# Scan decays kept in two PSUM banks, scanned tile by tile, with four banks for the other products

## What was changed

The decays no longer go to SBUF. Each tile's decays (128x512) are written to one of two PSUM banks, and the scan of that tile reads them there: 64 scans of 512 columns in a turn instead of 32 of 1024, each starting from 0.0, without the zeroed columns. ScalarE makes the decays of two tiles in each step as before, but they are those of the next step, not of the one after it, since a bank is free once the scan two tiles back is done. The two banks come from `pt`, which now has four. The semaphore `scanned` counts tiles instead of halves.

```diff
+RING_A = 2
-        m_dA = sb("m_dA", [P, NB, L])
-        pt = Products(sem, "pt", bank[0:6],
+        pt = Products(sem, "pt", bank[0:4],
-        ph = Products(sem, "ph", bank[6:8],
+        ph = Products(sem, "ph", bank[4:6],
+        decay_bank = bank[8 - RING_A:]
-            nc.gpsimd.memset(m_dA[:, :, 0:1], 0.0).then_inc(dA_zero, 1)
...
             def scan(seq, n, q):
-                at = (seq * N + n) * 2
-                rows = slice(q * HALF, (q + 1) * HALF)
-                dve.wait_ge(dA_done, at + q + 1)
-                dve.wait_ge(dBx_done, at + q + 1)
-                h, a, b = (v[:, rows, :].rearrange("p j t -> p (j t)") for v in (m_h[n % 2], m_dA, m_dBx))
-                nc.vector.tensor_tensor_scan(h, a, b, 0.0, ALU.mult, ALU.add).then_inc(scanned, 1)
+                dve.wait_ge(dBx_done, (seq * N + n) * 2 + q + 1)
+                for j in range(q * HALF, (q + 1) * HALF):
+                    k = n * NB + j
+                    dve.wait_ge(dA_done, seq * N * NB + k + 1)
+                    nc.vector.tensor_tensor_scan(m_h[n % 2][:, j, :], decay_bank[k % RING_A][:, :], m_dBx[:, j, :], 0.0,
+                                                 ALU.mult, ALU.add).then_inc(scanned, 1)
...
-            def decays(seq, r, n, q, first):
-                if not first:
-                    act.wait_ge(scanned, (seq * N + n - 1) * 2 + q + 1)
+            def decay(seq, r, k, first):
+                if k >= RING_A:
+                    act.wait_ge(scanned, seq * N * NB + k - RING_A + 1)
+                elif not first:
+                    before = max(v for v in range(N * NB) if v % RING_A == k)
+                    act.wait_ge(scanned, (seq - 1) * N * NB + before + 1)
+                n, j = k // NB, k % NB
                 if n == 0:
-                    act.wait_ge(dt_done, 2 * seq + q + 1)
-                for j in range(q * HALF, (q + 1) * HALF):
-                    last = nc.scalar.activation(m_dA[:, j, 1:], m_dt[r][:, j, 1:], ACT.Exp, scale=A[:, j, n:n + 1])
-                last.then_inc(dA_done, 1)
+                    act.wait_ge(dt_done, 2 * seq + j // HALF + 1)
+                nc.scalar.activation(decay_bank[k % RING_A][:, :], m_dt[r][:, j, :], ACT.Exp, scale=A[:, j, n:n + 1])\
+                    .then_inc(dA_done, 1)
...
-                        if n + 1 < N:
-                            if s:
-                                decays(t - 2, r, n + 1, q, False)
-                        elif b:
-                            decays(t - 1, 1 - r, 0, q, not s)
                         at = 2 * n + q
+                        if s:
+                            for k in range(2 * at + RING_A, min(2 * at + RING_A + 2, N * NB)):
+                                decay(t - 2, r, k, False)
+                        if b and at == 2 * N - 1:
+                            for k in range(RING_A):
+                                decay(t - 1, 1 - r, k, not s)
```

More of the change, by code:

```diff
@@ L795, in mixtures_and_scan @@
         dtx = sb("dtx", [P, NB, L])
-        m_dA = sb("m_dA", [P, NB, L])
-        picks_f = m_dA[64:64 + 3 * E0, 0:2, :].rearrange("p a (b n) -> p (a b) n", n=P)
         m_dBx = sb("m_dBx", [P, NB, L])
+        picks_f = m_dBx[64:64 + 3 * E0, 0:2, :].rearrange("p a (b n) -> p (a b) n", n=P)
         m_h = [sb(f"m_h{r}", [P, NB, L]) for r in range(2)]
@@ L872, in mixtures_and_scan @@
         dt_done = sem("dt_done")
-        dA_zero = sem("dA_zero")
         dtx_done = sem("dtx_done")
@@ L1091, in inputs @@
                 if not first:
-                    pool.wait_ge(scanned, (seq * N + n - 1) * 2 + q + 1)
+                    pool.wait_ge(scanned, (seq * N + n - 1) * NB + (q + 1) * HALF)
                 part = slice(q * HALF, (q + 1) * HALF)
@@ L1481, in _ @@
             act.wait_ge(pad_set, 1)
-            act.wait_ge(dA_zero, 1)
             def normalise(n, seq):
@@ L1800, in state @@
             def state(seq, n, i):
-                pe.wait_ge(scanned, (seq * N + n) * 2 + 2)
+                pe.wait_ge(scanned, (seq * N + n + 1) * NB)
                 pe.wait_ge(ph.free("h", n, i), ph.before(seq, "h", n, i))
```

## The program it belongs to

```python
dt = softplus(dt_r @ W_dt + b_dt)                     # (b, l, di)
A = -exp(A_log)                                       # (di, n)
dA = exp(einsum('bld,dn->bldn', dt, A))               # the decays
dBx = einsum('bld,bln->bldn', dt, Bm) * xs[..., None]
def step(h, inp):
    dA_t, dBx_t, C_t = inp
    h = dA_t * h + dBx_t
    return h, einsum('bdn,bn->bd', h, C_t)
h0 = zeros((b, di, n))
```

## Where the time went without the edit

| what | value |
|---|---|
| time before, median of 3 runs (lowest, highest) | 5111.15 us (5110.52, 5114.61) |
| the profiled execution: its time, its span | 5108.34 us, 5106.5 us |
| VectorE (DVE) busy over the span | 3480.9 us, 68% |
| TensorE (PE) | 4055.2 us, 79% |
| ScalarE (ACT) | 2546.6 us, 50% |
| GpSimd (POOL) | 2333.7 us, 46% |
| busy between 2500 and 2700 us: PE, DVE, ACT, POOL | 166.66, 184.48, 114.88, 124.54 of 200 us |
| scans from 1500 to 3900 us | 394 |

### Profiler output for the unedited kernel

One profiled execution on the slowest core, in us unless ns is written; L12 is line 12 of the kernel. 1 busy time (PEld: TensorE's weight loads), 2 busy tenths in 40 slices (PEclk: granted clock), 3 DMA queues, 4 the chain that ended last, 5 costly groups with the idle time before them and its releaser, 6 DMA issues. The chain is left out here.

```text
span 5106.5 us, 67305 instructions
## 1 busy us (share of the span) xinstructions
PE 4055.2 (79%) x21846; PEld 2794.0 (55%) x21846; DVE 3480.9 (68%) x4538; ACT 2546.6 (50%) x3418; POOL 2333.7 (46%) x1334
## 2 busy tenths in 40 slices
PE   3999999688888888888888888888887654599960
PEld 2766666345555555555555555555554433488850
DVE  4444444234999998998998998999999987100013
ACT  1777677324655654654654655655655332133310
POOL 1000000003557557567566566566576575433337
PEclk7999999898888898898988988988988666799985
DMA  2455557821211211121121122122111110666645
GB/s 89 105 159 168 162 169 202 254 57 48 66 48 56 61 59 49 51 72 51 52 68 55 50 64 59 50 63 60 52 60 39 32 35 24 230 231 234 234 154 153
DMA packets 342712, 500.98 MB, mean 98 GB/s; under 512 B 32202, under 2 KB 218827, under 8 KB 331867
## 3 DMA queue, kind: packets, MB, share of 16 engines
q1 hardware_dynamic: 314794, 375.60, 24.6%
q0 software_dynamic: 27568, 120.96, 7.1%
HBM read 390.86 MB, written 115.04 MB: 99 GB/s over the span
## 5 line engine op out<-in xcount | busy, mean ns | idle before, releaser
L1094 POOL TENSOR_TENSOR m_dBx<-dtx,m_B 128x1024 f32<-128x1024 f32 x512 | 1219.2, 2385 | 1081.5 <-DVE m_h L1358 1075.1
L1358 DVE TENSOR_TENSOR_SCAN m_h<-m_dA,m_dBx 128x1024 f32<-128x1024 f32 x512 | 1475.3, 2882 | 80.9 <-POOL m_dBx L1094 80.3
L1567 ACT ACTIVATE m_dA<-m_dt,A 128x511 f32<-128x511 f32 x1024 | 682.4, 713 | 1269.9 <-DVE m_h L1358 1268.5
L1804 PE MATMUL bank<-ident,m_h 128*128 128x128 f32 x4096 | 680.2, 312 | 519.9 <-DVE m_acc L1370 478.0
L1804 PEld LDWEIGHTS bank<-ident,m_h 128*128 128x128 f32 x4096 | 534.4, 160 | 765.9 <-DVE m_acc L1370 309.5
L1370 DVE SCALAR_TENSOR_TENSOR m_acc<-bank,m_CT,m_acc 128x512 f32<-128x512 f32 x960 | 663.8, 731 | 76.3 <-PE bank L1804 75.9
L1698 PE MATMUL bank<-f_xT,gu_w 128*128 128x512 f32 x1280 | 652.5, 659 | 3.3 <-issue 2.5
L1698 PEld LDWEIGHTS bank<-f_xT,gu_w 128*128 128x128 f32 x1280 | 263.1, 217 | 288.5 <-issue 288.5
L595 PE MATMUL t_bank<-t_T,t_V 128*16 128x128 f32 (+3 forms) x6144 | 398.0, 279 | 0.0
L2191 DVE TENSOR_TENSOR e_y<-e_bank,e_w 128x512 f32<-128x512 f32 x72 | 49.8, 691 | 492.6 <-PE e_bank L2256 492.6
L1047 POOL MEMSET half<- 128x4 f32 x1 | 0.1, 101 | 837.6 <-issue 837.6
(11 more groups left out here) (221 smaller groups left out, 6230.1 us busy)
## 6 DMA issues: line engine op xcount, KB each, us to landing
m_B<-b_rows SPq DMA_DIRECT2D x256, 256.0 KB, 3.3
t_T<-pad_coefficients SPq DMA_DIRECT2D x192, 304.0 KB, 3.6
gu_w<-in_gu_w SPq DMA_DIRECT2D x160, 256.0 KB, 3.8
convolved<-t_result SPq DMA_DIRECT2D x96, 256.0 KB, 2.4
t_conv<-convolved SPq DMA_DIRECT2D x96, 256.0 KB, 3.9
gated<-t_gated SPq DMA_DIRECT2D x96, 256.0 KB, 3.7
f_h<-gated SPq DMA_DIRECT2D x16, 1536.0 KB, 8.3
sorted_y<-e_y SPq DMA_DIRECT2D x72, 256.0 KB, 2.1
```

The costliest lines, as they stand in the source:

```text
L1094: nc.gpsimd.tensor_tensor(m_dBx[:, part, :], dtx[:, part, :], m_B[:, n % 2, :].unsqueeze(1).to_broadcast([P, HALF, L]), ALU.mult)\
L1358: nc.vector.tensor_tensor_scan(h, a, b, 0.0, ALU.mult, ALU.add).then_inc(scanned, 1)
L1567: last = nc.scalar.activation(m_dA[:, j, 1:], m_dt[r][:, j, 1:], ACT.Exp, scale=A[:, j, n:n + 1])
L1804: last = nc.tensor.transpose(ph.psum("h", n, i)[:, j * P:(j + 1) * P], m_h[n % 2][:, j, i * P:(i + 1) * P], ident[:, :])
```

## On the chip

The edit saved 1.3% of the run time.

The changed kernel takes 5044.6 us, median of 4 runs (5041.64 to 5045.87), against 5111.67 us before: a ratio of 0.9867, 95% interval 0.985 to 0.9884. That is 67 us, or 1.3%, faster. 147 us were forecast.

A forecast was written before the change was run, and what follows sets the result against it. The prediction took VectorE, busy 92% of a stretch against TensorE's 83%, to bound the pipeline. 5111 us less 297 for scans, plus 80 for decays and 70 for banks, gave 4964; it predicted 4965 us, range 4880 to 5070.

The forecast's parts named there:

- scans no longer pay for GpSimd: VectorE's scans with decays in PSUM: two of 512 columns cost about 2.3 us instead of 2.88, 297 us less over 512.
- Decays one step ahead cost 80 us: Where ScalarE lags, the next scan waits 1.9 us for decays; two or three waits a turn, 5 us x 16 = 80 us.
- Four banks cost 70 us: TensorE's products wait for VectorE's reads in the same step, so states come late: 4 to 5 us a turn, 70 us.
- The step that failed: VectorE bounds the pipeline of turns, so its 297 us of saved scan time counts fully, less 80 and 70 us given back.
- The other side, 5220 us by both couplings at every step: Late decays and bank waits bite at nearly every step: 0.8 us before each of 512 scan pairs, 410 us; slower 0.10.

## Review

### Why the direction was right and the size wrong

4965 us were forecast and 5044.6 measured, 67 us of gain instead of 147. The scans gave what was forecast; two PSUM banks fewer for TensorE's products took 101 us, and much of the rest was lost because VectorE, once lighter, waits for TensorE: 300.0 us ahead of the accumulation instead of 75.9.

**Main cause of the gain: scans no longer pay for GpSimd. Right.** The forecast took 2.88 us a pair down to 2.3 us, 297 us in all. VectorE's busy time fell by 300 us (3480.9 to 3180.8), 282 of it in the scans (1475.3 to 1193.4); none of the 1024 scans from PSUM takes over 1.23 us, where single ones from SBUF took up to 7.0 us. That GpSimd was the reason is shown without moving the decays at all: with GpSimd computing only 8 of 512 columns of each tile, scans from SBUF took 2.37 us each, and the kernel 4853.87 us against 5104.65. The forecast left out that VectorE's waits for GpSimd's products ahead of the scans would also fall, from 80.3 to 12.2 us. So some 368 us were freed, of which 40 went to new waits for decays at once, and 67 arrived.

**Decays one step ahead cost 80 us. Too large.** VectorE waits 40.4 us for decays in the changed kernel, half the term. With four banks and those small scan inputs on both sides, decays in PSUM with the short lead gave 4962.65 us and decays in SBUF with the long lead 4966.55 us. These two differ in place and lead: VectorE waited 40 us more ahead of the scans (49.9 instead of 10.4), and the scans took 30 us less (1192.1 instead of 1222.6). Together they cost nothing; the lead alone may cost up to some 30 us, which is an estimate from these rows.

**Four banks cost 70 us. Right in kind, too small.** Taking two banks from the kernel before and changing nothing else gave 5205.47 us against 5104.65, 101 us more; with the scan's inputs made small on both sides the two banks were worth 113 us (4966.55 and 4853.87). TensorE then waits until ScalarE and VectorE have read silu and hidden tiles out of the banks, as it does in the changed kernel (48.7 us for silu alone).

**The step that failed: it took VectorE's saved time for the pipeline's, less only what decays and banks return.** VectorE was busy 92% of a stretch, TensorE 83%, and from these averages the forecast let all 297 us through. In single steps of a turn TensorE's list between two states is longer than VectorE's step, and once VectorE is lighter it waits there: behind 6.28 us of down products it waited 5.74 us (before, 3.99 behind 6.49), behind the o_w products 3.53 us. Ahead of the accumulation its waits rose from 75.9 to 300.0 us, and ahead of the last sum of a sequence, which adds the skip term, from 19.8 to 46.5. That part of this needs no loss of banks is shown by the kernel before with small scan inputs and six banks: 409 us freed on VectorE, 251 us gained, and waits for states up to 193.2 us. That TensorE's list in these steps holds the changed kernel is shown by halving the down and o_w products: the changed kernel fell from 0.9867 to 0.9594 of the time before, 139 us, the kernel before by 26 us. Halving the gate and up products, behind which VectorE seldom waits, took as much off TensorE's busy time (184 us against 178) and brought 54 us. What the sum lacks is 118 to 130 us: 5111 less 297, plus the 101 to 113 us of the banks, is 4915 to 4927 us, and 5045 were measured. That 139 less 26 comes near it is no proof of the size, since half of these products is an arbitrary amount.

**The other side, 5220 us by both couplings at every step,** did not come about: the banks return 101 to 113 us, the decays' place and lead together none.

What stays open: the cost of the banks and that of TensorE's list are not separated cleanly inside the changed kernel, since no run had six banks for the products and decays in PSUM at once (eight banks do not suffice). How much of the accumulation's 300 us is due to each is therefore argued from neighbours. TensorE's clock ties the two together: after a wait of 3.48 us for a bank it was granted 0.50 of full speed, and 32 products that VectorE then waited for took 6.85 us instead of 4.94; what this costs over the kernel no run isolates. That the small inputs bring the changed kernel another 75 us shows that GpSimd still costs it something beside the scans: 47 us of VectorE's busy time, 39 us of its waits for states, and 31 us of TensorE's waits for a product of GpSimd (39.2 to 8.3).

### What to carry to other kernels

When one engine's saved time is to be counted as the kernel's, look at each step of the pipeline, not at the shares: for each step compare what the second engine does between two handovers (here up to 6.3 us) with what the first needs (a scan pair of 2.3 us and two accumulations of 1.4 us), and let through only what is left. Take the second engine's time from that very step: here 20 equal products took 4.48 us at a granted clock of 1.00 and 6.3 to 6.5 us where it began at 0.50, and that was where the first engine waited. Price a resource that the change takes away by itself; here two PSUM banks were worth 101 us of a 5105 us kernel and took more than the net gain. And where VectorE and GpSimd, both reading SBUF, stretch each other's instructions (here 2255 to 7026 ns for one form), moving one of VectorE's two operands to PSUM can remove the spread (1187 to 1230 ns for half the columns).

### What the runs showed of the hardware

- GpSimd gained as well: its busy time fell from 2333.7 to 2011.4 us with the same products. The product of step sizes and inputs (128x1024) went from a mean of 4222 to 2357 ns, and issuing an indirect DMA from 1738 to 998 ns. With four banks and the small scan inputs on both sides, so that GpSimd has the same work, they took 3292 and 1408 ns with scans from SBUF and 2360 and 994 ns with scans from PSUM: VectorE's scans hold up GpSimd as GpSimd's products hold up the scans.
- Two scans of 512 columns with one operand in PSUM (1203 ns each in the median) keep VectorE busy for 2.33 us, against 2.29 us for a scan of 1024 from SBUF that runs alone (the median from 1500 to 3900 us): splitting a scan in two and reading PSUM cost some 2%.
- GpSimd's product of the scan's inputs hardly changed (2385 to 2358 ns): of the 512, 335 had waited in the kernel before for a scan to end (1075.1 us), and VectorE then went on to operations with one operand in PSUM.
- TensorE's granted clock stood at one of two levels in these stretches: 0.50 (1.2 GHz) from 2515 to 2530 us of the changed kernel, after an idle time of 3.48 us, and 1.00 (2.4 GHz) from 2535 to 2540. 32 products of the C weights took 6.85 us all at the first level, and 4.94 in the kernel before, where the clock was 0.99 up to their middle and 0.50 from there.
